# Decoder layer: order of the work in the cross-attention periods, and fewer operations in the expert stage

### Which function is being tuned?

```
x = layernorm(x + attn(x))
kv = layernorm(ctx, gamma, beta);  q, k, v = projections, rope(q), rope(k)
p = softmax(q k^T * 8**-0.5 + bias(56, 1500));  a = (p v) Wout + b_out
gate = sigmoid(a Wgate + b_gate);  x = layernorm(x + gate * a + (1 - gate) * x)
gates = softmax(x w_router + b_router);  topv, topi = top_k(gates, 2)
pos = rank of the token in its expert, over 2N (token, choice) pairs;  keep = pos < 280
out_e = gelu(buf_e w1_e + b1_e) w2_e + b2_e
y = sum over the two choices of w * out[expert, pos], divided by the sum of w
x = layernorm(x + y)
```

### What does the change do?

In the cross-attention stage, the products with the values stand first in odd slots (chunks c-3 and c-2) and no longer last in even ones (c-2 and c-1). All three context loads for row p+4 are issued in slot 0, not one each in slots 0, 1 and 2. ScalarE copies out the sums of the row before in slot 2, behind the exponential, not in slot 1; their store moves from slot 3 to slot 4. VectorE's six pairs of statistics stand in slots 3, 3, 5, 6, 7, 9 and no longer in 5, 6, 7, 9, 10, 11, and the variance in slot 9, not 11.

In the last stage, the sums are turned and divided two tiles at a time over eight banks; GpSimd takes four of 16 tiles of the gating, one of two products of parts, and three of four additions; the running count goes by doubling steps; the block is found by rounding; the index comes in one form (tokens are stored twice for it); and the transposes of the expert rows that seven experts complete stand ahead of the last expert's second product.

```diff
                     first_rows()
+                if live(i, p + 4) and (not isinstance(i, int) or p + 4 >= 2):
+                    for r in range(NB):
+                        next_context(i, p + 4, r)
                 for c in range(NC):
...
                         negated_maxima(i, p + 1)
-                    if c < NB and live(i, p + 4) and (not isinstance(i, int) or p + 4 >= 2):
-                        next_context(i, p + 4, c)
                     if c == 7 and live(i, p + 2):
                         next_queries(i, p + 2)
-                    if c == 3 and (p - 1) % 2 and live(i, p - 1):
+                    if c == 4 and (p - 1) % 2 and live(i, p - 1):
                         sums(i, p - 1)
...
                 for c in range(NC):
+                    for d in (3, 2):
+                        if c == 1 and live(i, p - 1):
+                            values(i, p - 1, NC + 1 - d)
+                        if c > 1 and c % 2 and live(i, p):
+                            values(i, p, c - d)
                     if live(i, p):
...
                         pe.transpose(psum[0:NMX, BX, 0:128], mx1[:], ident).then_inc(gT_made, 1)
-                    for d in (2, 1):
-                        if c == 0 and live(i, p - 1):
-                            values(i, p - 1, NC - d)
-                        if c and c % 2 == 0 and live(i, p):
-                            values(i, p, c - d)
...
                                        psum[0:CH, 2 * (c % 2):2 * (c % 2) + 2, 0:HALF], ACT.Exp).then_inc(e_made, 1)
-                    if c == 1 and live(i, p - 1):
+                    if c == 2 and live(i, p - 1):
                         out(i, p - 1)
...
-            STATS_AT = (5, 6, 7, 9, 10, 11)
+            STATS_AT = (3, 3, 5, 6, 7, 9)
...
                         negate(i, p + 1)
-                    if c in STATS_AT and later(i, p + 4):
-                        statistics(i, p + 4, 2 * STATS_AT.index(c))
-                    if c == 11 and later(i, p + 4):
+                    for t in range(NC // 2):
+                        if STATS_AT[t] == c and later(i, p + 4):
+                            statistics(i, p + 4, 2 * t)
+                    if c == 9 and later(i, p + 4):
                         variance(dve, start, seq(i, p + 4))
...
             for n in range(4):
-                sp.dma_start(token_rows[:, 4 * n:4 * n + 4, :], x2[:, 4 * n:4 * n + 4, :]).then_inc(kept, 16)
+                for c in range(TOPK):
+                    sp.dma_start(token_rows[:, c, 4 * n:4 * n + 4, :], x2[:, 4 * n:4 * n + 4, :]).then_inc(kept, 16)
             sp.wait_ge(placed, 16 * NQ)
...
             pool.tensor_tensor(gated[:], gated[:], x1[:], ALU.subtract).then_inc(less_made, 1)
+            last = slice(NT - 4, NT)
+            pool.wait_ge(less_made, 1)
+            pool.tensor_tensor(x1[:, last, :], x1[:, last, :], x1[:, last, :], ALU.add).then_inc(less_made, 1)
+            pool.wait_ge(less_made, 2)
+            pool.wait_ge(sig_out, 1)
+            pool.tensor_tensor(gated[:, last, :], gated[:, last, :], x2[:, last, :], ALU.mult).then_inc(less_made, 1)
+            pool.wait_ge(less_made, 3)
+            pool.tensor_tensor(gated[:, last, :], gated[:, last, :], x1[:, last, :], ALU.add).then_inc(less_made, 1)
             pool.wait_ge(index_made, 1)
-            pool.wait_ge(kept, 64)
+            pool.tensor_tensor(parts[:, :, 0:NQ], inside, strided(C("high")[0:TP], [[1, TOPK * NT], [0, NQ]]),
+                               ALU.mult).then_inc(less_made, 1)
+            pool.wait_ge(index_made, 2)
+            pool.wait_ge(kept, 16 * 4 * TOPK)
             pool.wait_ge(zeroed, 16 * TOPK)
...
                     out=xb[:, j, :], out_offset=None, in_=tokens,
-                    in_offset=bass.IndirectOffsetOnAxis(ap=pick[:, j:j + 1], axis=0), bounds_check=N - 1,
+                    in_offset=bass.IndirectOffsetOnAxis(ap=back[:, j:j + 1], axis=0), bounds_check=TOPK * N - 1,
                     oob_is_err=False).then_inc(queued[j // 4], 16)
...
                         .then_inc(placed, 16)
+
+            for n in range(1, 4):
+                part = picked[:, 1, 4 * n:4 * n + 4, :]
+                pool.wait_ge(second_weighted, 4 * (n + 1))
+                pool.tensor_tensor(part, part, x2[:, 4 * n:4 * n + 4, :], ALU.add).then_inc(less_made, 1)
...
                     pe.wait_ge(got_o[t // 4], 16)
-                if t >= 2:
-                    pe.wait_ge(att_out, t - 1)
+                if t >= 8 and t % 2 == 0:
+                    pe.wait_ge(att_out, t - 6)
                 for l in range(2 * VH):
                     at = 128 * l - VW * (l % 2)
-                    mm = pe.transpose(psum[0:TP, t % 2, at:at + 128], o[:, t, l, :], ident)
-                mm.then_inc(oT_made, 1)
+                    mm = pe.transpose(psum[0:TP, t % 8, at:at + 128], o[:, t, l, :], ident)
+                if t % 2:
+                    mm.then_inc(oT_made, 1)
+            pe.wait_ge(att_out, NT)
             turn(pe, aT_made, att_out, att, TP, 4)
...
                         brought += 1
-                if e >= 1:
+                if e >= 1 and e < E:
                     outcome(e - 1)
-
-                whole = e - 1 if e < E else E
-                if e == E:
-                    pe.wait_ge(z_out, E)
-                elif whole > 0:
-                    pe.wait_ge(z_out, whole)
-                while whole > 0 and turned < NQ and (turned + 2) * TP <= whole * CAP:
-                    n = turned // 2
-                    if n >= 2:
-                        pe.wait_ge(zT_out, n - 1)
-                    for j in range(2):
-                        mm = pe.transpose(psum[0:TP, 6 + n % 2, j * D:(j + 1) * D],
-                                          obT[:, (turned + j) * TP:(turned + j + 1) * TP], ident)
-                    mm.then_inc(zT_made, 1)
-                    turned += 2
+                for whole in ((e - 1,) if e < E else (E - 1, E)):
+                    if whole == E:
+                        outcome(E - 1)
+                    if whole > 0:
+                        pe.wait_ge(z_out, whole)
+                    while whole > 0 and turned < NQ and (turned + 2) * TP <= whole * CAP:
+                        n = turned // 2
+                        if n >= 2:
+                            pe.wait_ge(zT_out, n - 1)
+                        for j in range(2):
+                            mm = pe.transpose(psum[0:TP, 6 + n % 2, j * D:(j + 1) * D],
+                                              obT[:, (turned + j) * TP:(turned + j + 1) * TP], ident)
+                        mm.then_inc(zT_made, 1)
+                        turned += 2
...
             dve.memset(xb[:], 0.0).then_inc(cleared, 1)
-            for t in range(NT):
-                dve.wait_ge(oT_made, t + 1)
-
-                p = psum[0:TP, t % 2, :]
-                own.link(dve.reciprocal(strided(rden[:, t % 2, :], [[4, 4], [1, 4]]),
-                                        strided(p, [[32, 4], [128, 4]], HD)))
-                dve.tensor_tensor(strided(att[:, t, :], [[4 * HD, 4], [HD, 4], [1, HD]]),
-                                  strided(p, [[32, 4], [128, 4], [1, HD]]),
-                                  strided(rden[:, t % 2, :], [[4, 4], [1, 4], [0, HD]]), ALU.mult)\
-                   .then_inc(att_out, 1)
+            for g in range(NT // 2):
+                dve.wait_ge(oT_made, g + 1)
+                p, over = psum[0:TP, 2 * (g % 4), :], rden[:, g % 2, :]
+                own.link(dve.reciprocal(strided(over, [[8, 4], [1, 8]]), strided(p, [[32, 4], [128, 8]], HD)))
+                dve.tensor_tensor(strided(att[:, 2 * g, :], [[HD, 4], [4 * HD, 8], [1, HD]]),
+                                  strided(p, [[32, 4], [128, 8], [1, HD]]),
+                                  strided(over, [[8, 4], [1, 8], [0, HD]]), ALU.mult).then_inc(att_out, 2)
             four = lambda a, n: a[:, 4 * n:4 * n + 4, :]
...
             dve.wait_ge(less_made, 1)
-            own.link(dve.tensor_tensor(gated[:], gated[:], x2[:], ALU.mult))
-            own.link(dve.scalar_tensor_tensor(out=gated[:], in0=x1[:], scalar=2.0, in1=gated[:],
-                                              op0=ALU.mult, op1=ALU.add))
+            most = slice(0, NT - 4)
+            own.link(dve.tensor_tensor(gated[:, most, :], gated[:, most, :], x2[:, most, :], ALU.mult))
+            own.link(dve.scalar_tensor_tensor(out=gated[:, most, :], in0=x1[:, most, :], scalar=2.0,
+                                              in1=gated[:, most, :], op0=ALU.mult, op1=ALU.add))
+            dve.wait_ge(less_made, 4)
             layernorm_dve(own, TP, gated, x2, stats, mv, rstd, std_in, (std_out, 1), x2_made)
+            own.mark(dve.memset(run, 0.0))
             dve.wait_ge(l_made, 1)
...
             dve.wait_ge(p_made, 1)
-            own.link(dve.memset(rt[:, 3, 0, :], 0.0))
-            own.link(dve.tensor_copy(rt[:, 4, :, :], psum[0:TP, 2, 0:NT * E].rearrange("p (t e) -> p t e", e=E)))
```

(69 more changed lines are left out.)

### What did one profiled run look like?

The page is one execution under the profiler, slowest core; times in us unless marked ns, Lnnn a source line. Parts: engine busy times, 40 slices in busy tenths (PEclk is TensorE's granted clock), DMA queues, the critical chain, the costliest instruction groups (busy, mean ns, idle before and its releaser), DMA issues. The chain is left out here.

```text
span 1125.1 us, 32197 instructions
## 1 busy us (share of the span) xinstructions
PE 946.4 (84%) x11036; PEld 701.2 (62%) x11036; DVE 806.8 (72%) x1930; ACT 758.0 (67%) x1269; POOL 762.6 (68%) x674
## 2 busy tenths in 40 slices
PE   6985579999999999999999999999999998653670
PEld 4544246677777777677777777777777776553450
DVE  6654588888888888888888888888888772376124
ACT  5643347878888887878888888778888866230324
POOL 6632488888887888888887788888888772010660
PEclk9986589999999999999999999999999999875795
DMA  7101546667676666676766666666766555641114
GB/s 225 57 17 36 115 115 164 176 175 191 171 182 168 177 163 174 160 188 173 183 177 169 181 162 170 164 185 170 187 175 173 141 148 145 210 162 34 37 40 104
DMA packets 82856, 167.22 MB, mean 149 GB/s; under 512 B 25418, under 2 KB 46570, under 8 KB 82296
## 3 DMA queue, kind: packets, MB, share of 16 engines
q1 hardware_dynamic: 80952, 163.36, 55.4%
q0 software_dynamic: 1280, 2.30, 0.7%
q10 hardware_dynamic: 576, 0.92, 0.2%
HBM read 80.58 MB, written 11.86 MB: 82 GB/s over the span
## 5 line engine op out<-in xcount | busy, mean ns | idle before, releaser
L1117 DVE TENSOR_REDUCE b_mx<-psum 128x1 f32<-128x500 f32 x672 | 427.6, 671 | 139.5 <-PE psum L1022 134.9
L1077 ACT ACTIVATE b_prob<-psum 125x896 f32<-125x896 f32 x384 | 352.5, 919 | 110.8 <-PE psum L972 109.0
L1022 PE MATMUL psum<-b_khi,b_qmax 128*128 128x500 f32 x672 | 239.7, 414 | 39.3 <-DVE b_mx L1117 37.0
L972 PE MATMUL psum<-b_qstack,b_stack 123*125 123x224 f32 x1536 | 260.9, 292 | 6.8 <-ACT b_prob L1077 2.5
L972 PEld LDWEIGHTS psum<-b_qstack,b_stack 123*125 123x125 f32 x1536 | 199.4, 188 | 45.8 <-issue 33.6
L955 PEld LDWEIGHTS psum<-b_prob,cross_vx 125*32 125x32 f32 x6144 | 140.5, 109 | 86.7 <-issue 79.8
L1184 POOL TENSOR_TENSOR b_kt<-b_kt,tab 128x500 f32<-128x500 f32 x96 | 120.4, 1254 | 105.9 <-DVE b_kt L1125 105.8
L955 PE MATMUL psum<-b_prob,cross_vx 125*32 125x112 f32 x6144 | 187.6, 262 | 1.5 <-ACT b_o L1060 0.9
L202 ACT ACTIVATE xin<-xin,ctx_shift,ctx_rstd 125x128 f32<-125x128 f32 x384 | 170.7, 489 | 24.5 <-POOL ctx_shift L194 24.5
L1177 POOL TENSOR_TENSOR b_qstack<-b_qs,ct 96x896 fp32r<-96x896 f32 x96 | 159.9, 1680 | 0.0
L1022 PEld LDWEIGHTS psum<-b_khi,b_qmax 128*128 128x128 f32 x672 | 113.1, 194 | 61.7 <-DVE b_mx L1117 55.3
(11 more groups left out here) (201 smaller groups left out, 990.7 us busy)
## 6 DMA issues: line engine op xcount, KB each, us to landing
b_stack<-b_khi SPq DMA_DIRECT2D x256, 187.5 KB, 3.2
b_qstack<-bias_nodes SPq DMA_DIRECT2D x384, 91.0 KB
xin<-ctx_in SPq DMA_DIRECT2D x96, 256.0 KB, 3.5
b_stack<-b_klo SPq DMA_DIRECT2D x128, 187.5 KB, 3.5
c_w<-w SPq DMA_DIRECT2D x2, 2048.0 KB, 12.0
o_sums<-b_o SPq DMA_DIRECT2D x16, 224.0 KB, 3.1
c_o<-o_sums SPq DMA_DIRECT2D x4, 896.0 KB, 7.8
b_qs<-xq_split SPq DMA_DIRECT2D x96, 28.0 KB, 1.9
```

Source lines behind the costliest of these rows:

```text
L972: mm = pe.matmul(psum[0:CH, 2 * (c % 2) + g // 2, GC * (g % 2):GC * (g % 2 + 1)], stack[0:97 + 2 * HAT, n % 2, g, c * CH:(c + 1) * CH], qs ...
L1022: pe.matmul(psum[:, BK + (seq(0, n) * NU + j) % 2, 0:KB], qmax[:, n % 2, :, :].rearrange("p h q -> p (h q)")[:, 128 * m:128 * (m + 1)], kh ...
L1077: act.activation(prob[:, c % 4, :].rearrange("p (a c) -> p a c", a=2), psum[0:CH, 2 * (c % 2):2 * (c % 2) + 2, 0:HALF], ACT.Exp).then_inc( ...
L1117: dve.tensor_reduce(mx[:, m, r:r + 1], psum[:, BK + (seq(0, n) * NU + j) % 2, 0:KB], AX.X, ALU.max)\
```

### What were the times without the change?

| what | value |
| --- | --- |
| time, median of 3 runs | 1131.09 us (1130.22 to 1131.32) |
| profiled execution, its own time / its span | 1126.94 / 1125.1 us |
| share of the span: PE, DVE, ACT, POOL | 84%, 72%, 67%, 68% |
| 190 to 980 us (mostly cross-attention): PE, DVE, ACT, POOL busy of 790 us | 737.6, 618.9, 619.8, 610.5 us; granted clock 0.99 |
| chunk exponential, L1077, mean | 919 ns |
| one statistics operation, L1132, mean | 278 ns |
| gate product and sum, L1550 and L1551 | 2.30 us each |
| parts, L1605, two operations | 1.48 us |
| last addition, L1673, each of four | 0.70 us |

### What was expected?

The prediction took TensorE, 93% busy, to bound cross-attention (some 790 of 1126 us), and the chain ending last to bound the last stage. Sum: 1131 - 3 (cross-attention) - 6.5 (last stage) = 1121.5 us; range 1110 to 1130.

### Faster or slower?

The kernel now needs 9.5% more time.

The changed kernel takes 1239.27 us (median of 4 runs, 1236.53 to 1245.23) against 1131.2 us: 1.0954 times as long, 95% interval 1.0901 to 1.1007. The profiled execution took 1236.96 us, its span is 1235.1 us.

The account below looks back on a forecast made before the run.

Parts of the forecast that it names:

- the price of the variance in its new place: Cross-attention: emptying slots 10 and 11 of statistics and variance should almost wholly remove TensorE's 1.16 us wait; no cost in slot 9.
- The copy of the sums behind the exponential: Cross-attention slot 2: values start only after exponential and copy, near 528.75 instead of 529.05, leaving about 0.3 us gain.
- Statistics in slot 3, loads in slot 0: Cross-attention: statistics delay slot 4's rotation 0.45 us; if loads delayed bias or statistics the value projection, 1138 us (slower: 0.12).
- The same sequence on TensorE: Cross-attention: values at the end of an even slot or start of the next odd one leave TensorE's order unchanged.
- The last stage: After cross-attention: almost everything lies on the chain that ends last; about 6.5 us saved, with overheads.
- gate product and sum, a quarter on GpSimd: Last stage, gating: a quarter of two 2.3 us operations goes to GpSimd, saving 1.1 us.
- running count: Last stage: shrinks from 3.4 us to five operations of 0.32, saving 1.8 us.
- blocks, parts and one-hot rows: Last stage: forecast at -0.7 us, its share of the 1.6 us that parts and indices lose together.
- index after the product: Last stage: forecast at -0.9 us, its share of the 1.6 us that parts and indices lose together.
- last but one expert's rows to the end of the scatters: Last stage: two of the six scatters at the end, 1.1 us each, are issued earlier, saving 2.0 us.
- the end behind the scatters: Last stage: the final additions save 0.7 us.

### Why was the prediction wrong?

The forecast was 1121.5 us, 1110 to 1130; the change made it 1239.27 us, 1.0954 times the kernel before (1.0901 to 1.1007).

**The main cause: the variance of the context, moved from slot 11 to slot 9 of each cross-attention period, stands behind GpSimd's running operations.** With that line alone put back to slot 11 the changed kernel took 1132.69 us, 1.0003 times the kernel before: 106.6 of the 108 us. The variance is four VectorE operations on 12 elements in a partition, 0.18, 0.17, 0.17 and 1.11 us before the change. In slot 9 they took 1.23, 0.17, 1.12 and 1.61 us (medians), 4.1 us in all, and each long one ended where a GpSimd operation of 1.25 to 1.69 us on SBUF ended. With that GpSimd work cut to a few columns, and the variance still in slot 9, they took 0.18, 0.17, 0.17 and 0.17 us and the kernel 1137.35 us. VectorE's maxima, which read PSUM and run among the same GpSimd work, kept their length: 673 ns on average against 671 before.

The Trainium skill has this on its page "SBUF — State Buffer", section "Who interferes with whom": a VectorE instruction with two SBUF inputs contends with a GpSimd instruction that reads SBUF, and whichever comes second blocks for the whole of the other's instruction. The trace agrees, by those ends and by the 0.17 us where no such neighbour runs.

**The step that failed** was the price of the variance in its new place, which the forecast put at nothing. Taking statistics and variance out of slots 10 and 11 "should remove that wait almost wholly", it said of TensorE's 1.16 us for maxima in slot 2; it asked what the work would free where it left, and not what runs on GpSimd where it went. In slot 9 the 1.6 us of the variance became 4.1 us. The wait of slot 2 did go, but VectorE now reached the maxima late behind the variance, and a wait of 2.29 us came in slot 11. With the statistics moved and the variance left in slot 11 the wait went and none for maxima took its place, so that half of the step held. The kernel before already showed the sign: the last of the four operations took 1.11 us where the others took 0.17 to 0.18, beside a GpSimd operation that ended with it (start us, us, engine line):

```profile
524.00 0.18 DVE L170 TENSOR_TENSOR ctx_apart<-ctx_stats 125x12 f32<-125x12 f32 x1
...
524.31 1.28 POOL L1192 TENSOR_TENSOR b_klo<-b_kt,b_khi 128x500 fp32r<-128x500 f32 x1 [0.69 <-ACT b_khi L1068]
...
524.51 1.11 DVE L177 SCALAR_TENSOR_TENSOR ctx_square<-ctx_square,ctx_apart 125x12 f32<-125x12 f32 x1
```

**How 2.5 us of stretch in four small operations became 3.6 us a period.** A period went from 25.42 to 29.04 us. TensorE's idle time (600 us less its busy time, over the periods in them) went from 1.31 to 3.41 us a period: the longer wait for maxima, and 0.73 us in which the values wait for the copy of the sums. The other 1.5 us are busy time, 24.1 to 25.6 us. More than half of them go with the clock. Behind about every second wait of 2.3 us (11 of 21) the granted clock was 0.68 to 0.70 in a stretch of 5.3 us, a mixture of its two levels, 2.4 and 1.2 GHz, and two key products (L1000) took 1.75 us there where they take 1.06 at full clock; behind the others, just as long, it stayed at 1.00. Periods of the first kind take 29.9 us and those of the second 28.1, so the clock costs 1.8 us where it falls and 0.9 us a period in the mean. So the wait cost more than its length. In a period at full clock (491.7 to 519.8 us) TensorE was still busy 24.8 us, 0.7 more than before; what that is stays open. In the kernel before, with its 1.16 us wait in each period, the granted clock was 1.00 over the same 300 to 900 us; after the change it was 0.97. The Trainium skill's page "TensorE: Matmul & The Clock Gate", section "HAM oscillation — how this bites in real kernels", tells of loops whose waits drop the clock to half rate in every turn; this trace agrees in kind, by the 0.68 against 1.00, but here the clock dropped behind about every second wait and not in every turn.

**The copy of the sums behind the exponential.** The forecast that the values would start only after the copy, leaving 0.3 us of the gain, was right in mechanism: with the variance back in slot 11 the wait for maxima (1.16 us) went, 0.73 us of waiting for the copy came, and a period took 25.29 us, 0.13 less than before, where 0.1 was forecast. TensorE was idle 0.30 us less in it, as forecast, and busy 0.17 us more; the forecast had put such a loss down to the rotation, which is not shown. Beside the slow variance the copy cost more: with it alone put back to slot 1 the changed kernel took 1204.62 us, 34.7 us less.

**Statistics in slot 3, loads in slot 0.** Forecast to push the rotation of slot 4 back by 0.45 us. In the period read, the four statistics took 0.86 us, 0.5 us of it in time that VectorE had idled, and the rotation began 0.35 us after the product with the values next to it, against 0.20 us before: it was pushed back by 0.15 us, a third of the forecast. The value projection's weights waited 0.19 us for it. No run moved the statistics or the loads alone, but with both moved and the variance back in slot 11 the kernel took as long as before, so neither is the cause of the loss.

**The same sequence on TensorE.** That moving the products with the values from the end of even slots to the start of odd ones changes nothing follows from the order in the code: the same chunks stand between the same neighbours. No run moved them alone.

**The last stage** was forecast to gain 6.5 us and gained 3.6 (156.4 to 152.8 us from the load of sums to the end). The pieces, by the chain before and after:

| piece | forecast, us | measured, us |
| --- | --- | --- |
| turning and dividing the sums | none | 12.1 to 10.2 |
| gate product and sum, a quarter on GpSimd | -1.1 | 4.67 to 5.71 |
| running count | -1.8 | 3.3 to 1.6 |
| blocks, parts and one-hot rows | -0.7 | 8.3 to 8.5 |
| index after the product | -0.9 | 1.7 to 0.9 |
| last but one expert's rows to the end of the scatters | -2.0 | 13.0 to 12.1 |
| the end behind the scatters | -0.7 | 24.6 to 25.4 |

The forecast's 1.6 us for parts and indices together is split here. Four terms failed. Gating and parts failed for the cause found above, the other way round in gating: GpSimd's product of 512 elements took 2.76 us beside VectorE's 1.76 us product of two SBUF inputs, where GpSimd's sum of 512 elements just ahead of it, without such a neighbour, took 1.04. The first of four comparisons for the one-hot rows took 2.04 us where the others take 1.08, beside GpSimd's parts. The final additions moved to GpSimd (1.26 us each) but the last group then waited for ScalarE's weighting and for GpSimd, 1.44 us on VectorE. And while the first of these additions ran, a VectorE operation on 4 elements in a partition, on the chain that ended last, took 1.25 us where the other three like it take 0.17 to 0.20, and ended with GpSimd's:

```profile
1217.37 1.26 POOL L1369 TENSOR_TENSOR c_o<-c_o,c_x 112x512 f32<-112x512 f32 x1 [9.02 <-ACT c_o L1533]
1217.41 1.25 DVE L1708 TENSOR_SCALAR c_rstd<-c_mv 112x4 f32<-112x4 f32 x1
```

The scatters go out one after another, 1.25 us apart (the forecast had 1.1). Before, two began at 1088.65 and 1089.90 us and the six behind them from 1092.03 on, so GpSimd lost only 0.9 us between them; after, all eight begin without a gap, from 1198.69 to 1207.41. That gap was all that an earlier issue could save: 0.9, not 2.0 us.

These rows of the timeline after the change show the gating (start us, us, engine line, [idle before]):

```profile
1110.42 1.76 DVE L1572 TENSOR_TENSOR c_gated<-c_gated,c_x 112x1536 f32<-112x1536 f32 x1 [1.98 <-ACT c_x L1503]
1110.53 2.76 POOL L1342 TENSOR_TENSOR c_gated<-c_gated,c_x 112x512 f32<-112x512 f32 x1 [0.59 <-ACT c_x L1503]
...
1112.21 2.70 DVE L1573 SCALAR_TENSOR_TENSOR c_gated<-x,c_gated 112x1536 f32<-112x1536 f32 x1
1113.37 2.66 POOL L1344 TENSOR_TENSOR c_gated<-c_gated,x 112x512 f32<-112x512 f32 x1
```

VectorE's product began first and GpSimd's ended 1.1 us after it (1112.18 and 1113.29). A split over both engines ran one behind the other. The statistics behind them began at 1116.14, 5.7 us after the gate was ready (1110.43).

**What stays open.** With the variance back in slot 11 the kernel equals the one before, though its last stage is 2.5 us shorter and its period 0.13 us. In its one trace the stretch from the first scores to the load of sums gained only 0.4 us (801.8 against 802.2), and the first scores come at 174.0 us, against 166.4 before. From the last reduction of the first row's maxima to these scores it took 11.3 us (11.4 before); the rest lies ahead of it, at a lower granted clock (0.81 against 0.87 from 40 to 80 us, 0.54 against 0.63 from 120 to 160 us). The changed kernel with GpSimd's work cut short from 247 us on reached that reduction at 155.3 us, at 0.87, against 155.0 before, so the change need not lengthen that stretch: executions differ there. All but one of the executions with the variance in slot 11 spread over 1126.7 to 1136.5 us, and whether their median hides a gain of the last stage is not shown.

### What carries over to other kernels?

When an operation moves to another slot, look up in the trace what GpSimd runs there: a VectorE operation with two SBUF inputs, however small, can last as long as the GpSimd operation beside it, and the other way round; in one place here one with a single input did too (1.25 us instead of 0.17). The profile shows this as the operation's own length, not as idle time, so compare an operation's shortest and longest duration and look for ends that coincide. And price a TensorE wait with the clock behind it: as the wait of each period grew from 1.16 to 2.29 us, the mean granted clock went from 1.00 to 0.97, and each period in which the clock fell took 1.8 us more than one in which it did not.

### What was not expected of the hardware?

Operations on 12 elements took 1.1 to 1.6 us instead of 0.17 us, in all 21 periods from 300 to 900 us and with a spread under 0.05 us, as the order of both engines repeats. Behind a wait of 2.29 us the granted clock was 0.68 over 5.3 us in which TensorE was busy for 4.92; behind the wait one period earlier, of 2.31 us, it was 1.00.
